# A vision-tower kernel: queries through Wk Wq', keys as the normed rows, and a reordered tokenizer

## The edit

In the setup TensorE forms the product of Wq and Wk, transposed by the host, and the vectors for the biases. The tokenizer projects queries with that product and values with Wv; the turned rows' high and low halves, written straight to `k_hi` and `k_lo`, are the keys. The loops over strips are unrolled. VectorE's order in round i becomes: evacuate strip i, convolve strip i+1, low half of strip i-1, low halves of the values of strip i-2, statistics of strip i. The norm is done by ScalarE, the low halves of queries by GpSimd, those of values by VectorE. In the attention each block of 256 queries gets a further small product with the normed rows (`class_key`), and VectorE adds its result to the maxima and takes it from what is subtracted (`shift`). The diff is cut; the class row, the scales and the names follow suit.

```diff
+        def _(pe):
+            pe.wait_ge(s.qkv_in, 16 * 3)
+            for i in range(DC):
+                cols = slice(i * P, (i + 1) * P)
+                for e in range(DC):
+                    nc.tensor.matmul(ps[:, i, 0:D], g.w_raw[:, 0, e, cols], g.w_raw[:, 1, e], start=e == 0,
+                                     stop=e == DC - 1)
+            pe.wait_ge(s.both, 1)
...
-            def high(i, k):
+            def norm(i):
+
+                act.wait_ge(s.rstd, i + 1)
+                wait(act, s.aT, i)
+                for t in range(SUB):
+                    nc.scalar.activation(g.a[:, t], g.h[:, t], ACT.Identity, scale=g.rstd[:, t:t + 1],
+                                         bias=g.away[:, t:t + 1])
+                act.drain().then_inc(s.a, 1)
+
...
+            def queries(i, c):
+
+                act.wait_ge(s.proj, i * 4 + c + 1)
+                wait(act, s.q_lo, (i - 1) * DC + c + 1)
+                nc.scalar.activation(g.p_f[:, c], ps[:, PROJ + c], ACT.Identity, scale=g.ratio[:, 0:1],
+                                     bias=g.bq[:, c:c + 1])
+                act.drain().then_inc(s.q_f, 1)
+                nc.scalar.activation(g.q_hi[:, c, cols(i)], g.p_f[:, c], ACT.Copy).then_inc(s.q_hi, 1)
+
+            def values(i, half):
+
+                t = i * SUB + 2 * half
+                act.wait_ge(s.proj, i * 4 + DC + half + 1)
+                nc.scalar.activation(g.v_hi[:, t:t + 2, 0:D], ps[:, PROJ + half].rearrange("p (t d) -> p t d", d=D),
+                                     ACT.Copy, scale=g.ratio[:, 1:2]).then_inc(s.v_hi, 1)
+
+            for i in range(2):
+                padded(i)
+            start(0)
+            for i in range(2, 4):
+                padded(i)
+            start(1)
+            for i in range(4, NQB):
+                padded(i)
+            for i in range(1, NQB + 2):
+                if i + 1 < NQB:
+                    start(i + 1)
+                if i <= NQB:
+                    norm(i - 1)
+                if i >= 2:
+                    for c in range(DC):
+                        queries(i - 2, c)
+                    for half in range(2):
+                        values(i - 2, half)
+                if i <= NQB:
+                    high(i - 1)
...
             def root(i):
                 pool.wait_ge(s.var, i + 1)
-                pool.tensor_tensor(g.rstd[:], g.var[:], g.expo[:, 0:SUB], ALU.pow).then_inc(s.rstd, 1)
...
+                pool.tensor_tensor(g.rstd[:], g.var[:], g.expo[:, 0:SUB], ALU.pow)
+                pool.drain()
+                pool.tensor_tensor(g.away[:], g.away[:], g.rstd[:], ALU.mult).then_inc(s.rstd, 1)
+
+            def low(i, c):
+                pool.wait_ge(s.q_hi, i * DC + c + 1)
+                pool.tensor_tensor(g.q_lo[:, c, cols(i)], g.p_f[:, c], g.q_hi[:, c, cols(i)], ALU.subtract)\
+                    .then_inc(s.q_lo, 1)
+
+            for i in range(1, NQB + 2):
+                if i <= NQB:
                     root(i - 1)
...
+                if i >= 2:
+                    for c in range(DC):
+                        low(i - 2, c)
...
             def upper(i):
 
-                pe.wait_ge(s.xn, i + 1)
+                pe.wait_ge(s.xn, min(i + 2, NQB))
...
+            def project_queries(i, c):
                 pe.wait_ge(s.a_lo, i + 1)
...
+                wait(pe, s.v_lo, (i - 1) * 2 + c + 1)
+                products(nc, ps[:, PROJ + c], [(g.w_hi[:, 0, q, c * P:(c + 1) * P], g.w_lo[:, 0, q, c * P:(c + 1) * P],
+                                                g.k_hi[:, q, cols(i)], g.k_lo[:, q, cols(i)]) for q in range(DC)])\
+                    .then_inc(s.proj, 1)
+
+            def project_values(i, half):
+                pe.wait_ge(s.q_f, i * DC + half + 1)
+                for u in range(2):
+                    t = i * SUB + 2 * half + u
+                    keys = slice(t * P, (t + 1) * P)
+                    mm = products(nc, ps[:, PROJ + half, u * D:(u + 1) * D],
+                                  [(g.k_hi[:, q, keys], g.k_lo[:, q, keys], g.w_hi[:, 1, q], g.w_lo[:, 1, q])
+                                   for q in range(DC)])
+                mm.then_inc(s.proj, 1)
+
+            upper(0)
+            for i in range(NQB + 2):
+                if i + 1 < NQB:
                     upper(i + 1)
...
+                if i < NQB:
+                    linear(i)
+                if i >= 2:
+                    for c in range(DC):
+                        project_queries(i - 2, c)
+                    for half in range(2):
+                        project_values(i - 2, half)
+                if 1 <= i <= NQB:
                     turn(i - 1)
...
-                for t in range(SUB):
-                    nc.vector.tensor_tensor(g.h[:, t], ps[:, t // 2, (t % 2) * D:(t % 2 + 1) * D], g.lin_b[:], ALU.add)
+                wait(dve, s.a, i)
+                for u in range(2):
+                    nc.vector.tensor_tensor(g.h[:, 2 * u:2 * u + 2], ps[:, u].rearrange("p (t d) -> p t d", d=D),
+                                            g.lin_b[:].unsqueeze(1).to_broadcast((P, 2, D)), ALU.add)
                 dve.drain().then_inc(s.h_made, 1)
+
+            def moments(i):
+
                 stats(nc, dve, g, g.h, SUB)
+                nc.vector.tensor_scalar(g.away[:], g.mv[:, :, 0], -1.0, None, ALU.mult)
                 dve.drain().then_inc(s.var, 1)
...
+            def low(i):
                 dve.wait_ge(s.a_hi, i + 1)
-                nc.vector.scalar_tensor_tensor(out=g.a_lo[:, k], in0=ps[:, 2:4], scalar=A_SCALE, in1=g.a_hi[:, k],
-                                               op0=ALU.mult, op1=ALU.subtract)
+                nc.vector.scalar_tensor_tensor(out=g.k_lo[:, :, cols(i)], in0=ps[:, TURN:TURN + DC], scalar=A_SCALE,
+                                               in1=g.k_hi[:, :, cols(i)], op0=ALU.mult, op1=ALU.subtract)
                 dve.drain().then_inc(s.a_lo, 1)
...
+            def values_low(i, half):
+                t = i * SUB + 2 * half
+                dve.wait_ge(s.v_hi, i * 2 + half + 1)
+                nc.vector.scalar_tensor_tensor(out=g.v_lo[:, t:t + 2], in0=ps[:, PROJ + half].rearrange(
+                    "p (t d) -> p t d", d=D), scalar=g.ratio[:, 1:2], in1=g.v_hi[:, t:t + 2, 0:D],
+                    op0=ALU.mult, op1=ALU.subtract).then_inc(s.v_lo, 1)
+
+            conv(0)
+            for i in range(NQB):
+                rows(i)
+                if i + 1 < NQB:
+                    conv(i + 1)
+                if i >= 1:
+                    low(i - 1)
+                if i >= 2:
+                    values_low(i - 2, 0)
+                    values_low(i - 2, 1)
+                moments(i)
+            low(NQB - 1)
+            for i in range(NQB - 2, NQB):
+                values_low(i, 0)
+                values_low(i, 1)
 
...
             def shift(j):
 
...
                 nc.vector.reduce_max(g.mq[:], ps[:, MISC].rearrange("p (u k) -> p u k", k=QA), axis=AX.X)
                 dve.drain()
-                nc.vector.tensor_tensor(g.mq[:], g.mq[:], g.ck_s[:], ALU.max)
+                nc.vector.tensor_tensor(g.mq[:], g.mq[:], g.q_row[:], ALU.add)
+                dve.drain()
+                nc.vector.tensor_tensor(g.mq[:], g.mq[:], g.ck_s[:, 0:2], ALU.max)
                 dve.drain()
                 nc.vector.tensor_scalar(g.mq[:], g.mq[:], g.lift[:], None, ALU.subtract)
                 dve.drain()
+                nc.vector.tensor_tensor(g.q_row[:], g.mq[:], g.q_row[:], ALU.subtract)
+                dve.drain()
                 for u in range(2):
-                    nc.vector.tensor_scalar(g.diag[:, u * P:(u + 1) * P], g.ident[:], g.mq[:, u:u + 1], None, ALU.mult)
+                    nc.vector.tensor_scalar(g.diag[:, u * P:(u + 1) * P], g.ident[:], g.q_row[:, u:u + 1], None,
+                                            ALU.mult)
                 dve.drain().then_inc(s.diag, 1)
-                nc.vector.tensor_tensor(g.ck_d[:], g.ck_s[:], g.mq[:], ALU.subtract).then_inc(s.ck_sub, 1)
+                nc.vector.tensor_tensor(g.ck_d[:], g.ck_s[:, 0:2], g.mq[:], ALU.subtract).then_inc(s.ck_sub, 1)
...
             def class_key(j):
 
                 wait(pe, s.sub, (j - 1) * UNITS)
-                for u in range(2):
-                    out, m = ps[:, SHIFT + j % 2, QA + 2 * u:QA + 2 * u + 2], 0
-                    for c in range(DC):
-                        for part in (g.q_hi, g.q_lo):
-                            mm = nc.tensor.matmul(out, part[:, c, j * QA + u * P:j * QA + (u + 1) * P], g.c_k[:, c],
-                                                  start=m == 0, stop=m == 2 * DC - 1)
-                            m += 1
+                for n, (x, xl, y) in enumerate(((g.q_hi, g.q_lo, g.c_k), (g.k_hi, g.k_lo, g.d_w))):
+                    for u in range(2):
+                        at = QA + 4 * n + 2 * u
+                        out, m = ps[:, SHIFT + j % 2, at:at + 2], 0
+                        for c in range(DC):
```

(163 more changed lines are left out.)

128 lines of the change are left out of this document (63 added, 65 removed).

## The computation

```python
B, IMG, D, E, F = 2, 64, 256, 8, 1024              # 4096 image tokens and a class token per image
xn = x * scale + shift                             # batch norm
y = depthwise_conv3x3(xn, conv_w) + conv_b         # 'SAME', one filter for each of 256 channels
h = concat([cls_tok, y @ lin_w.T + lin_b])         # [2, 4097, 256]
a = (h - mean(h)) / sqrt(var(h) + eps)
Q, K, V = a @ Wq + bq, a @ Wk + bk, a @ Wv + bv
h = h + softmax(Q @ K.T / sqrt(D)) @ V
h = h + mixture_of_experts(layernorm(h))           # 8 experts, top 1, a capacity for each
```

## The kernel as it stood

| | before |
|---|---|
| time, median of 3 runs | 2581.79 us (2579.84 to 2587.92) |
| the profiled execution | 2582.72 us, its span 2580.9 us |
| TensorE (PE) busy | 2288.8 us (89%) |
| VectorE (DVE) busy | 1732.7 us (67%) |
| ScalarE (ACT) busy | 1450.5 us (56%) |
| GpSimd (POOL) busy | 1071.6 us (42%) |
| PE by slices, tenths | 3879999999999994889999999999982988888886 |
| DVE by slices, tenths | 3893667766767664892666767767662777777765 |
| PEclk by slices, tenths | 9999999999999997999999999999995999999998 |

### Its profile

How to read it: one execution, slowest core, us unless ns; L and a number is a source line. 1 busy time by engine, 2 the same in 40 slices (tenths; PEclk the granted TensorE clock), 3 DMA queues, 4 the chain that set the end, 5 groups by cost and what they waited for, 6 DMA issues and landing times. The chain is left out here.

```text
span 2580.9 us, 50111 instructions
## 1 busy us (share of the span) xinstructions
PE 2288.8 (89%) x18646; PEld 1818.6 (70%) x18646; DVE 1732.7 (67%) x3311; ACT 1450.5 (56%) x2504; POOL 1071.6 (42%) x1011
## 2 busy tenths in 40 slices
PE   3879999999999994889999999999982988888886
PEld 1446888888888872446888888888872655555554
DVE  3893667766767664892666767767662777777765
ACT  2345566666666662344666666666661655544553
POOL 0243344444545460233344544445462334344432
PEclk9999999999999997999999999999995999999998
DMA  2000000100110012000000100010023132323311
GB/s 87 28 30 9 10 18 18 34 18 18 34 34 18 18 50 75 32 31 3 10 18 18 34 18 27 26 34 18 18 69 103 40 81 88 99 81 101 99 35 21
DMA packets 87769, 103.17 MB, mean 40 GB/s; under 512 B 30733, under 2 KB 65814, under 8 KB 87532
## 3 DMA queue, kind: packets, MB, share of 16 engines
q1 hardware_dynamic: 71980, 69.66, 9.2%
q0 software_dynamic: 13376, 30.34, 4.2%
q10 hardware_dynamic: 2176, 0.01, 0.0%
HBM read 59.14 MB, written 45.21 MB: 40 GB/s over the span
## 5 line engine op out<-in xcount | busy, mean ns | idle before, releaser
L681 PE MATMUL ps<-arena 128*128 128x256 f16 (+4 forms) x3136 | 896.8, 286 | 74.8 <-DVE arena L1624 42.4
L683 PE MATMUL ps<-arena 128*128 128x256 f16 (+4 forms) x3136 | 895.8, 286 | 0.0
L682 PE MATMUL ps<-arena 128*128 128x256 f16 (+4 forms) x3136 | 895.8, 286 | 0.0
L999 POOL TENSOR_TENSOR arena<-arena 128x512 f16<-128x512 f32 x512 | 557.9, 1093 | 675.1 <-ACT arena L1041 667.8
L1030 ACT ACTIVATE arena<-ps 128x512 f32<-128x512 f32 x512 | 306.0, 598 | 506.4 <-PE ps L683 504.7
L1195 PE MATMUL ps<-arena 128*128 128x257 f16 x2048 | 560.8, 274 | 10.3 <-ACTq L711 10.3
L1197 PE MATMUL ps<-arena 128*128 128x257 f16 x2048 | 557.8, 272 | 0.0
L1196 PE MATMUL ps<-arena 128*128 128x256 f16 x2048 | 557.3, 272 | 0.0
L1092 DVE TENSOR_TENSOR arena<-ps,arena 128x512 f32<-128x512 f32 x480 | 330.6, 689 | 328.7 <-ACT arena L1030 326.8
L681 PEld LDWEIGHTS ps<-arena 128*128 128x128 f16 (+1 forms) x3136 | 308.7, 98 | 178.8 <-issue 55.7
L1035 ACT ACTIVATE arena<-arena,score 128x512 f32<-128x512 f32 x512 | 365.5, 714 | 1.5 <-DVE arena L1080 1.3
(11 more groups left out here) (239 smaller groups left out, 2619.2 us busy)
## 6 DMA issues: line engine op xcount, KB each, us to landing
token_rows<-arena SPq DMA_DIRECT2D x16, 1026.0 KB
arena<-in_L_ffn_w SPq DMA_DIRECT2D x16, 1024.0 KB, 13.7
arena<-in_xT SPq DMA_DIRECT2D x16, 512.0 KB, 4.0
residual_rows<-arena SPq DMA_DIRECT2D x16, 512.0 KB, 2.9
arena<-residual_rows SPq DMA_DIRECT2D x16, 512.0 KB, 4.4
out_tokens<-arena SPq DMA_DIRECT2D x16, 512.0 KB
arena<-token_rows,arena POOLq DMA_INDIRECT x88, 4.0
out_tokens<-arena POOLq DMA_INDIRECT x88
```

The source lines that it names most:

```text
L681: nc.tensor.matmul(out, x_hi, y_hi, start=start and i == 0, stop=False)
L682: nc.tensor.matmul(out, x_hi, y_lo, start=False, stop=False)
L683: last = nc.tensor.matmul(out, x_lo, y_hi, start=False, stop=stop and i == len(parts) - 1)
L999: pool.tensor_tensor(g.pl[:, v % RING], kept(v), g.ph[:, v % RING], ALU.subtract).then_inc(s.p_lo2, 1)
```

## Timing with the edit

Change in run time: +1.3%.

The kernel became slower: 2616.04 us (median of 4, 2613.86 to 2623.0) against 2583.73 us (median of 4, the three runs above and one more, 2579.84 to 2587.92); ratio 1.0129, 95% interval 1.0104 to 1.0155, so 27 to 40 us. The profiled execution of the change took 2623.0 us, its span is 2621.1 us. It is the slowest of the four, 7 us above their median, while the profiled execution before lies at its median; so sums from this trace come out some 7 us too long.

The account below looks back on a forecast made before the run. VectorE was taken to set the tokenizer's pace and TensorE to bound attention. Losses of 18 (tokenizers), 7 (attention) and 3 us (setup) summed to 28, shaded to 22: 2603 us, 8 in 10 between 2576 and 2622.

Parts of the forecast that it names:

- this wait: Tokenizer, ahead of each evacuation: VectorE idles through root, small product, four norms and three handovers, about 4 us.
- first strips: Tokenizer start: linear layer and evacuation now lie between the first two convolutions, upper taps wait; 6 us lost a batch.
- The steady strip: Tokenizer: VectorE's own work of about 18 us plus idling makes 22 us a strip; no gain, perhaps 2 us a batch lost.
- The relief from GpSimd: Tokenizer convolution: with GpSimd left two low halves of six, a strip's twelve products fall from about 12.7 to 9.9 us.
- The end of a tokenizer: Tokenizer end, through statistics, norm, transpose and two rounds of products: taken as 1 us longer.
- VectorE's added small steps hide: Attention, taken as bound by TensorE: the small steps added to VectorE hide, so no cost was put on them.
- The products of the attention: Attention on TensorE: eight more products of two columns in each of 32 blocks, 256 in all, cost 7 us.
- The setup: Setup, a chain run once: the product of weights adds 3 us.
- The shading: Whole kernel: summed loss of 28 us lowered to 22, since the relief from GpSimd may be larger.

## Afterwards

### Why the prediction was right in its direction, and where it missed

**The main cause.** The kernel lost 1.29% because VectorE's new order puts the evacuation of a strip right behind the statistics of the strip before and ahead of the next convolution. With one buffer for the rows it then has to wait, idle, for GpSimd's root and ScalarE's norm: 3.72 us in each steady strip. The prediction named this wait and put it at 4 us. With the next convolution ahead of the evacuation again, and all else of the change kept, the kernel ran in 2580.0 us beside 2591.65 us for the kernel before (0.9942), 1.87% below the change. With a second buffer of the rows instead, which takes away the norm's wait alone, it ran in 2598.86 us (1.0026). So the wait costs 1.03%, 27 us of the loss of 33 (uncertain by 8), and the rest of the order another 0.84%; with both gone the change is a gain of 0.58%. By the traces the latter is in the first strips: with the second buffer the evacuation still waited 9.4 us for the linear layer, in four waits of the first tokenizer, and with the convolution ahead it did not; the stretch of the convolutions was 9.4 us shorter in the first tokenizer (115.4 against 124.8) and 14.3 in the second, the whole tokenizers 4.6 and 11.9, as their ends were longer.

**The steady strip was mis-sized.** The prediction summed VectorE's own work to 18 us and the strip to 22 us, slower than the 21.4 us before. It took 20.55 us, less than before: 16.8 of work and 3.7 of waiting. The relief from GpSimd came about as estimated (the twelve products of the convolution, put at 9.9 us, took 10.4 us with their drains); the other operations and the gaps between them, 8.1 us in that sum, took 6.4.

**The end of a tokenizer was undersized.** The prediction took it as 1 us longer. From the last product of the convolution to the next stage it grew by 5.2 us (38.1 to 43.3) in the first tokenizer and by 4.0 in the second. The last strip passes statistics, root, norm, turn, products and evacuations with little beside it. TensorE's granted clock there was 0.60 to 0.77 from 215 us to the end of the tokenizer, where it had been 1.00 and 0.99 from 195 to 225 us before. Most of this growth comes and goes with the clock. Over the traces of the change and of the four experiments the end took 42.6 to 44.8 us in the six tokenizers whose last 10 us had a granted clock of 0.71 or 0.72 (44.8 with the convolution ahead, where the end holds one evacuation more), and 38.3 to 39.9 us in the four where it was 1.00; with VectorE's row steps left out the same kernel had 42.8 us in its first tokenizer and 39.5 in its second. What decides between the two is open. All before that end, first strips and steady strips together, was put at 8 us a tokenizer and came to 5.0 in each (10.2 less 5.2, 9.0 less 4.0).

**The step that failed: "VectorE's added small steps hide" in the attention.** In the last block TensorE has no scores of a next one to make, and the shift is in the open. It waited 5.0 us instead of 1.2 and came back at the level of 1.2 GHz (granted clock 0.50 in the next 5 us). From the last block to the next stage it took 7.4 and 7.9 us longer. With the four steps left out the kernel ran at a ratio of 1.0073 to the kernel before, in place of 1.0129: 14 us of the loss of 33, uncertain by 8. In its trace TensorE's wait in the last block of the first attention was 1.0 us, and the two ends were 5.1 and 5.7 us shorter; the other 2.3 and 2.2 us are not explained. In the middle the steps hid in the trace of the change, where the stretch from first to last block grew by no more than the products' 3.5 us. They do not always: in the traces of three kernels that keep them (a second buffer, the convolution ahead, upper taps waiting for one strip less) that stretch took 654.7 to 663.4 us, and TensorE waited for the shift in two to five places of an attention, in the change in two. Without them it took 654.5 and 657.8 us. What sets these waits off is open, and so is how much of the measured loss they carry.

**The products of the attention.** Put at 7 us for both images, from 132 such products that took 3.6 us (27 ns each); in the trace of the change the stretch from first to last block grew by 3.5 us an image, as forecast. The first block came 2.6 us sooner after the opening of each attention, which the prediction did not have.

**The setup.** Put at 3 us, it was 0.7 in the trace of the change (38.9 us against 38.2) and 1.0 to 3.0 in the four others with the same setup. TensorE forms the product of the weights from 6.45 us on, while the vectors for VectorE are still landing (9.8 us).

**The sum.** The terms summed to 28 us and were shaded to 22; measured were 32 to 33. By the traces, whose difference of 40.2 us holds 7 us too much and 3.2 us of the unchanged experts, the tokenizers lost 19.2 us where 18 were forecast, which is luck: strips too long and ends too short cancelled; the attentions 17.1 where 7 were (ends 15.3 and products 7.0, less 5.2 from the openings); the setup 0.7 where 3 were. The shading went the wrong way.

The strip and the small steps both depend on what GpSimd costs VectorE. In the Trainium skill, SBUF — State Buffer, section "Who interferes with whom", the rule is that only the port pair shared by the two causes contention, and as an exclusive lock. The rows agree in kind: products of the convolution from two SBUF operands took 1.41 us for two alone and 2.79 us beside GpSimd before the change, a step on two numbers a partition took 0.16 us alone and up to 1.04 beside it, and the low half of the rows, which has one operand in PSUM, took 1.22 or 1.23 us in all 32 cases, beside GpSimd's root too.

### What to carry to other kernels

When an operation moves from one engine to another, look at what the first engine does next: if that overwrites the operation's input, the move has made a wait, and the wait is as long as the whole chain between. Put a long piece of independent work in between, or a second buffer; here order alone turned a loss of 1.3% into a gain of 0.6%. A chain that is hidden in the middle of a loop can be in the open in its last block, and the wait there can be followed by a lower clock. And one trace is not enough for a stretch whose length depends on the clock: the same end of a tokenizer took 38.3 or 43.3 us.

### What the runs showed of the hardware

- An operation of VectorE on 128x2 numbers took 0.16 us, and up to 1.04 us beside a low half of GpSimd, which takes 1.09 us. At the last block's shift three steps in a row ended at 937.36, 938.41 and 939.47 us, while GpSimd made three low halves from 936.26 to 939.44 us, 1.06 us each: there the neighbour's length is the cost, not their own.
- A stretch of 5 us in which TensorE worked 0.34 us was followed by one at a granted clock of 0.50. In the change's steady strips, where it stood 3.16 us at the value products, the next products of 256 columns then came every 0.21 us (141.13 to 143.88 us; granted clock 0.52 from 141 to 144), and those behind them every 0.11 us (1.00 from 144 on).
- The end of a tokenizer, with the same work, took 38.3 to 39.9 us where the granted clock of its last 10 us was 1.00, and 42.6 to 43.3 where it was 0.71.
- Eight products of two columns cost 0.22 us together (3.5 us over 16 blocks) in an otherwise full TensorE, although the profile gives each 163 ns.
